# Three more halves of the down projection as three fp32r passes with high and low parts

## The edit

The down projection is also split for both halves of expert 7 (halves 14 and 15) and for the first half of expert 8 (half 16). Half 17 stays fp32. ScalarE makes the high part of half 16's h ahead of the silu of half 17, where elsewhere it comes behind the silu; VectorE makes the low part of it ahead of the two products of half 17. The high and low weights of gate and up drop the unused place of expert 0.

```diff
-    SPLIT_DOWN = [2, 4, 6]
+    SPLIT = [4, 5, 8, 9, 12, 13, 14, 15, 16]
+    SPLIT_DOWN = sorted({g // HALVES for g in SPLIT})
...
-        gu_hi = sb("gu_hi", [P, EX, 2, F], F32R)
-        gu_lo = sb("gu_lo", [P, EX, 2, F], F32R)
+        gu_hi = sb("gu_hi", [P, EX - 1, 2, F], F32R)
+        gu_lo = sb("gu_lo", [P, EX - 1, 2, F], F32R)
...
         def split_half(g):
-            e, half = divmod(g, HALVES)
-            return SPLIT_DOWN.index(e) * HALVES + half if e in SPLIT_DOWN else None
+            return SPLIT.index(g) if g in SPLIT else None
+
+        def split_cols(e):
+            return slice(0, F) if HALVES * e + 1 in SPLIT else slice(0, F // HALVES)
...
             def down_high(e):
                 act.wait_ge(s_dn[e], 16)
-                nc.scalar.activation(dn_hi[:, SPLIT_DOWN.index(e), :], dn_raw[:, e, :], ACT.Copy).then_inc(s_dhi, 1)
+                cols = split_cols(e)
+                nc.scalar.activation(dn_hi[:, SPLIT_DOWN.index(e), cols], dn_raw[:, e, cols], ACT.Copy).then_inc(s_dhi, 1)
...
                 if n >= NS:
-                    e, half = divmod(n - NS, HALVES)
-                    act.wait_ge(s_down, SPLIT_DOWN[e] * HALVES + half + 1)
+                    act.wait_ge(s_down, SPLIT[n - NS] + 1)
...
             for g in range(2, G):
+                if g == G - 1:
+                    h_high(g - 1)
                 silu_of(g)
-                if split_half(g - 1) is not None:
+                if split_half(g - 1) is not None and g < G - 1:
                     h_high(g - 1)
...
             def down_low(e):
-                n = SPLIT_DOWN.index(e)
+                n, cols = SPLIT_DOWN.index(e), split_cols(e)
                 dve.wait_ge(s_dhi, n + 1)
-                nc.vector.tensor_tensor(dn_lo[:, n, :], dn_raw[:, e, :], dn_hi[:, n, :].bitcast(F32),
+                nc.vector.tensor_tensor(dn_lo[:, n, cols], dn_raw[:, e, cols], dn_hi[:, n, cols].bitcast(F32),
                                         ALU.subtract).then_inc(s_dlo, 1)
...
+            h_low(G - 2)
             dve.wait_ge(s_down, G - NH)
             dve.wait_ge(s_silu, G)
             for k, cols in enumerate(BLOCKS):
```

More of the change, by code:

```diff
@@ L261, in weight_high @@
                 act.wait_ge(s_gu[e], 16)
-                nc.scalar.activation(gu_hi[:, e, m, :], gu_raw[:, e, m, :], ACT.Copy).then_inc(s_whi, 1)
+                nc.scalar.activation(gu_hi[:, e - 1, m, :], gu_raw[:, e, m, :], ACT.Copy).then_inc(s_whi, 1)
             def input_high(e):
@@ L360, in weight_low @@
                 dve.wait_ge(s_whi, split_of(e, m))
-                nc.vector.tensor_tensor(gu_lo[:, e, m, :], gu_raw[:, e, m, :], gu_hi[:, e, m, :].bitcast(F32),
+                nc.vector.tensor_tensor(gu_lo[:, e - 1, m, :], gu_raw[:, e, m, :], gu_hi[:, e - 1, m, :].bitcast(F32),
                                         ALU.subtract).then_inc(s_wlo, 1)
@@ L482, in gate @@
                     else:
-                        mm = three(ps, gu_hi[:, e, 0, f], gu_lo[:, e, 0, f], x2T_hi[:, :], x2T_lo[:, :])
+                        mm = three(ps, gu_hi[:, e - 1, 0, f], gu_lo[:, e - 1, 0, f], x2T_hi[:, :], x2T_lo[:, :])
                 mm.then_inc(s_gate, 1)
@@ L493, in up @@
                     else:
-                        mm = three(ps, gu_hi[:, e, 1, f], gu_lo[:, e, 1, f], xs_hi[:, e, :], xs_lo[:, e, :])
+                        mm = three(ps, gu_hi[:, e - 1, 1, f], gu_lo[:, e - 1, 1, f], xs_hi[:, e, :], xs_lo[:, e, :])
                     if k == PAIR - 1 or g == G - 1:
@@ L501, in down_of @@
                 if n is not None:
-                    pe.wait_ge(s_dlo, n // HALVES + 1)
+                    place = SPLIT_DOWN.index(e)
+                    pe.wait_ge(s_dlo, place + 1)
                     pe.wait_ge(s_hlo, n + 1)
@@ L506, in down_of @@
                         cols = slice(k * N, (k + 1) * N)
-                        mm = three(down_ps[:, 0:N], dn_hi[:, n // HALVES, d], dn_lo[:, n // HALVES, d],
+                        mm = three(down_ps[:, 0:N], dn_hi[:, place, d], dn_lo[:, place, d],
                                    h_hi[:, n % NS, cols], h_lo[:, n % NS, cols], first=False, last=False)
```

## What the kernel has to compute

```python
g = einsum('bsd,edf->ebsf', h, Wg)
u = einsum('bsd,edf->ebsf', h, Wu)
expert_outs = einsum('ebsf,efd->ebsd', silu(g) * u, Wd)      # Wd: 512 x 128 for each expert
expert_output = einsum('be,ebsd->bsd', gating_probs, expert_outs)
shared = einsum('bsf,fd->bsd', silu(h @ Sg) * (h @ Su), Sd)
x = x + (1.0 - sg) * expert_output + sg * shared
```

## The kernel as it stood

| what | value |
|---|---|
| median of 3 runs | 59.06 us (59.01 to 59.44) |
| the profiled execution: time, span of its slowest core | 59.45 us, 57.9 us |
| spans of the 8 cores | 56.5 to 57.9 us |
| granted TensorE clock, 8 cores | 0.995 to 1.000 |
| PE, DVE, ACT busy | 92%, 68%, 52% |
| PE's share of the chain that ended last | 92% |

### Profiler output for the unedited kernel

The page is one execution under the profiler, slowest core; times in us unless marked ns, Lnnn a source line. Parts: engine busy times, 40 slices in busy tenths (PEclk is TensorE's granted clock), DMA queues, the critical chain, the costliest instruction groups (busy, mean ns, idle before and its releaser), DMA issues.

```text
span 57.9 us, 1252 instructions; the slowest of 8 cores (56.5 to 57.9 us)
## 1 busy us (share of the span) xinstructions
PE 53.5 (92%) x368; PEld 49.0 (85%) x368; DVE 39.6 (68%) x96; ACT 30.2 (52%) x61; POOL 1.8 (3%) x10
## 2 busy tenths in 40 slices
PE   2999999996999999999999999999999999999910
PEld 1766789984888999999999999999999999999700
DVE  1534047864499999599899699899699896044020
ACT  0450081205898746848788749689649553404000
POOL 4300000130000000000000000000000000000000
PEclk9999999999999999999999999999999999999999
DMA  0598889799999999997100000000000000000002
GB/s 0 144 257 181 266 245 276 229 349 371 331 347 298 331 320 354 321 324 283 54 7 0 11 0 0 0 0 0 0 0 0 6 0 11 0 0 0 0 0 91
DMA packets 3050, 7.83 MB, mean 135 GB/s; under 512 B 346, under 2 KB 612, under 8 KB 3044
## 3 DMA queue, kind: packets, MB, share of 16 engines
q1 hardware_dynamic: 3024, 7.74, 42.5%
q10 hardware_dynamic: 20, 0.01, 0.1%
HBM read 7.62 MB, written 0.13 MB: 134 GB/s over the span
## 4 chain that ended last, share of the span: by engine, by line
PE 92%; issue 1%; DVE 1%; ACT 1%; DVEq 0%; ACTq 0%
PE down_ps L517 18%; PE gate_ps L429 13%; PE up_ps L471 7%; PE gate_ps L471 7%; PE gate_ps L473 7%; PE gate_ps L472 6%; PE up_ps L473 6%; PE up_ps L472 6%; PE gate_ps L481 3%; PE up_ps L492 3%; PE down_ps L473 2%; PE down_ps L472 2%; PE down_ps L471 2%; PE gate_ps L435 2%; PE up_ps L444 1%; PE gate_ps L444 1%
## 5 line engine op out<-in xcount | busy, mean ns | idle before, releaser
L258 ACT ACTIVATE silu<-gate_ps 128x512 f32<-128x512 f32 x18 | 10.7, 597 | 11.6 <-PE gate_ps L473 11.6
L365 DVE TENSOR_TENSOR h<-up_ps,silu 128x512 f32<-128x512 f32 (+1 forms) x18 | 12.1, 673 | 5.8 <-ACT silu L258 5.7
L517 PE MATMUL down_ps<-h,dn_raw 128*128 128x256 f32 x48 | 12.0, 379 | 0.0
L361 DVE TENSOR_TENSOR gu_lo<-gu_raw,gu_hi 128x512 fp32r<-128x512 f32 x16 | 10.9, 685 | 0.9 <-ACT gu_hi L262 0.8
L471 PE MATMUL gate_ps<-x2T_hi,gu_hi 128*128 128x256 f32 x32 | 10.9, 339 | 0.0
L262 ACT ACTIVATE gu_hi<-gu_raw 128x512 fp32r<-128x512 f32 x16 | 9.8, 621 | 0.0
L517 PEld LDWEIGHTS down_ps<-h,dn_raw 128*128 128x128 f32 x48 | 8.4, 190 | 0.7
L473 PE MATMUL gate_ps<-x2T_lo,gu_hi 128*128 128x256 f32 x32 | 9.0, 280 | 0.0
L472 PE MATMUL gate_ps<-x2T_hi,gu_lo 128*128 128x256 f32 x32 | 8.9, 280 | 0.0
L471 PE MATMUL up_ps<-xs_hi,gu_hi 128*128 128x256 f32 x31 | 8.8, 283 | 0.1
L473 PE MATMUL up_ps<-xs_lo,gu_hi 128*128 128x256 f32 x31 | 8.7, 282 | 0.0
(11 more groups left out here) (83 smaller groups left out, 67.2 us busy)
## 6 DMA issues: line engine op xcount, KB each, us to landing
gu_raw<-in_gate_up SPq DMA_DIRECT2D x9, 512.0 KB, 12.9
dn_raw<-in_down SPq DMA_DIRECT2D x9, 256.0 KB, 13.6
small_in<-in_small SPq DMA_DIRECT2D x1, 329.5 KB, 2.8
w_in<-in_w SPq DMA_DIRECT2D x1, 192.0 KB, 3.4
outT<-result SPq DMA_DIRECT2D x1, 128.0 KB, 1.7
tables_in<-in_tables ACTq DMA_DIRECT2D x1, 10.0 KB
```

Source lines behind the costliest of these rows:

```text
L258: nc.scalar.activation(silu[:, g % NP, :], gate_ps[g % NP][:, :], ACT.Silu).then_inc(s_silu, 1)
L361: nc.vector.tensor_tensor(gu_lo[:, e, m, :], gu_raw[:, e, m, :], gu_hi[:, e, m, :].bitcast(F32), ALU.subtract).then_inc(s_wlo, 1)
L365: nc.vector.tensor_tensor(h[:, g % NH, cols], up_bank(g, k)[:, cols], silu[:, g % NP, cols], ALU.mult).then_inc(s_h, 1)
L517: mm = nc.tensor.matmul(down_ps[:, 0:N], dn_raw[:, e, d], h[:, g % NH, k * N:(k + 1) * N], start=g == 0 and k == 0, stop=g == G - 1 and k ...
```

## On the chip

Faster: a run takes 0.73% less time than it did.

| | before | after |
|---|---|---|
| median of 20 runs | 59.38 us (59.01 to 59.55) | 58.89 us (58.32 to 59.09) |
| ratio after / before | | 0.9927, 95% interval 0.9907 to 0.9947 |
| the profiled execution: time, span of its slowest core | 59.45 us, 57.9 us | 58.77 us, 57.2 us |
| PE, DVE, ACT busy | 92%, 68%, 52% | 92%, 74%, 57% |

The account below looks back on a forecast made before the run. The prediction took TensorE to bound the kernel from 46 us to the last matmul. Three split halves, each saving 0.15 to 0.16 us, take about 0.46 us off 59.06 us, giving 58.6 us, range 58.35 to 59.0 us.

Parts of the forecast that it names:

- starting value: Time of the kernel before the change, from which the forecast subtracted its saving: 59.06 us.
- TensorE alone bounds the kernel at the change: From 46 us to the last matmul the chain of waits is TensorE alone; shortening its stream shortens the time.
- A plain half costs 0.86 us, a split one 0.71 us, three of them give 0.46 us: Down projections of halves 14 to 16: each split half saves 0.15 to 0.16 us, together about 0.46 us.
- The added copies fall into idle time, almost no new wait: ScalarE and VectorE each add two weight copies and three of h, where both engines wait for TensorE.
- The margin at the end is only 0.1 us: Half 16's last low part is there at 53.1 us; TensorE finishes half 15's down projection at 53.2 us.
- 53.2 us: When TensorE finishes half 15's down projection: 52.68 less 0.16, plus 0.71 us.
- The way to a slower kernel: Up to 48 us, expert 7's weight copy delays low parts; TensorE stops 0.3 us per half: 59.5 us; chance 0.07 (over 1% slower).
- 58.6 us: Likeliest time of the whole kernel: 59.06 - 0.46 us, range 58.35 to 59.0 us.

## Afterwards

### Why the prediction was right, and where its starting value and its margin were not

The main cause: three of the kernel's fp32 down-projection halves became cheaper on TensorE, the engine that carried the whole end of the chain, by 0.14 to 0.15 us each, and everything else that was added fitted into idle time. The kernel went from 59.38 to 58.89 us, ratio 0.9927 (0.9907 to 0.9947). "The stretch" below is the time from ScalarE's first copy of x2T to VectorE's final addition, within one core. Point by point:

- *TensorE alone bounds the kernel at the change, and a shorter stream there shortens the time one for one.* Right. The stretch was 42.03 to 42.04 us on all eight cores before, and 41.59 to 41.61 us after. With the three new halves and the order at the end taken back, and the new buffer layout kept, it was 42.03 to 42.05 us again; with expert 7 alone split, and the old order at the end, it was 41.74 to 41.75 us.
- *A plain half costs 0.86 us, a split one 0.71 us, three of them give 0.46 us.* Nearly: after the change half 14 took 0.72 us and halves 15 and 16 together 1.43 us, and the gain was 0.44 us in that stretch. The price can be read as passes: 0.86 / 2 = 0.43 us for one fp32 matmul with 256 columns, 0.71 / 6 = 0.118 us for one fp32r matmul, 3.6 times less. The Trainium skill (FP8 and Floating Point Precision, TensorE Precision Notes) says that a true fp32 product takes four passes through the array, high and low part each with each; the trace agrees roughly, with 3.6 measured where four passes against one would be 4. Three fp32r matmuls leave out low times low. If that fourth pass were all, a half would save a quarter of 0.86 us, 0.22 us; at full clock it saved 0.14 to 0.15 us, since an fp32r matmul costs 0.118 us where a quarter of an fp32 one is 0.108 us. At a granted clock of 0.81, with expert 7 alone split, the two agree: a plain half took 1.05 us, a split one 0.80 us, and 0.25 us is a quarter. What holds the fp32r matmuls at 0.118 us at full clock is not shown.
- *The added copies fall into idle time, almost no new wait.* Right. VectorE's busy time rose from 39.6 to 42.3 us and ScalarE's from 30.2 to 32.6 us, and TensorE waited for none of it. The 0.44 us gained in the stretch are what the chain of waits gives for the three halves (0.43 us), so the copies cost at most 0.01 or 0.02 us. With the copies made but the matmuls left in fp32, the stretch was the same as without the copies (47.61 to 47.68 us in two profiles, against 47.54 to 47.67 us); this was seen at a mean granted clock of about 0.865 only, where the end is not tight, and stays untried at 1.0.
- *The margin at the end is only 0.1 us.* The size is right: one more VectorE instruction of 0.60 us ahead of the low part of half 16 stopped TensorE for 0.48 us, so the margin was 0.12 us, and with what the stop itself cost the stretch grew by 0.55 us, more than the whole gain. But the terms of its sum were off and cancelled, which is luck. It had the last low part 1.8 us behind the end of half 16's product (0.7 + 0.4 + 0.7 us) and TensorE at half 16 about 1.9 us behind it. After the change the low part was ready 1.57 us behind it (52.64 against 50.38 + 0.69), since instructions in a row start closer together than they last; TensorE's matmul started 1.80 us behind it (52.87), as 53.2 us was the time at which the matmul before it ends, not at which the next can start; and from the end of the low part to a matmul that has waited for it are 0.15 us, for which the sum had no term. With the prediction's own 1.8 us for the low part TensorE would have stopped, by about 0.15 us.
- *The way to a slower kernel: low parts that come late and stop TensorE.* It did not happen where the change was put: the low part of expert 7's down weights started at 47.33 and TensorE came to it at 50.01, with no wait. But the mechanism is real. With expert 5 split in place of expert 7 and half 16, three split experts stood in a row, VectorE was busy for 5.00 of 5.00 us (40 to 45 us), TensorE stopped twice for it, and the stretch was 43.05 to 43.06 us, 1.01 us slower than before, from the same kind of saving. Experts 7 and 8 have that room because the weight splits for later experts have run out: no expert is left behind them to prepare, and VectorE's last low part of gate and up weights starts at 45.33 in the trace after.
- *58.6 us.* The time was 58.89 us, inside the range of 58.35 to 59.0, but 0.29 us above the point. The difference is the starting value: 59.06 us came from three runs, and over 20 runs the kernel before took 59.38 us; 0.46 us off that is 58.92 us. The sum itself, 0.46 us, is within 0.03 us of the 0.43 us that the ratio gives and of the 0.49 us between the medians. The starting value, 0.32 us low, used up most of the 0.4 us that the range had above its point; 0.11 us of it were left. As a ratio, 58.6 / 59.06 = 0.992 was right to a thousandth.

### What to carry to other kernels

Where one engine carries the chain without a gap, price a change by the distance between starts of its instructions (0.71 against 0.86 us for a half here), not by their durations, which overlap. Then ask for each new helper instruction when it must be done, and where its engine has room: the same split of one expert was worth 0.30 us in expert 7 and cost 1.01 us in expert 5. And when a gain is smaller than the spread between cores or between runs, measure a stretch inside the kernel between two events that every core has; it held to 0.02 us where the spans differed by 1.4 us.

### What the runs showed of the hardware that was not expected

- A stop of TensorE costs more than its length. Behind each of the three stops seen at full clock (two with expert 5 split, one with the added VectorE instruction), the matmul after the one that had waited came 0.19 to 0.20 us on instead of 0.12, so 0.07 to 0.08 us were added.
- A lower clock does not slow everything on TensorE by the same share. From a granted clock of 1.00 to 0.81 a plain fp32 half went from 0.86 to 1.05 us and a split one from 0.72 to 0.80 us, so splitting expert 7 was worth 0.53 us in the stretch there, against 0.30 us.
- VectorE's durations overlap as matmuls do: a subtraction or product of 128x512 in fp32 has a duration of 0.68 us, but in a row they start 0.60 us apart (38.95, 39.55 and 40.15 in the kernel with expert 5 split).
